# Layer 3 attention: each part of a corner's causal mask written to its own 32 key rows, with 32x32 weights instead of 32x128

**Profiler page.** How to read it: one execution, slowest core, us unless ns; L and a number is a source line. 1 busy time by engine, 2 the same in 40 slices (tenths; PEclk the granted TensorE clock), 3 DMA queues, 4 the chain that set the end, 5 groups by cost and what they waited for, 6 DMA issues and landing times. The chain is left out here.

```text
span 2451.1 us, 41334 instructions
## 1 busy us (share of the span) xinstructions
PE 2028.6 (83%) x14039; PEld 1317.8 (54%) x14039; DVE 1437.9 (59%) x4030; ACT 1187.9 (48%) x2412; POOL 470.0 (19%) x546
## 2 busy tenths in 40 slices
PE   3435998467848999999999999999788248999988
PEld 3223996346834555555555555555477224454557
DVE  4675223532247777777777777777544456777725
ACT  1222553323436666666666666666322312566663
POOL 0164551143420111111110000000045320000000
PEclk9866998768959999999999999999899656999989
DMA  3412662044451000000000000001065323242201
GB/s 128 129 43 92 232 228 81 9 140 155 174 169 23 10 10 9 10 10 10 10 8 1 1 1 1 1 1 53 30 197 192 122 73 110 66 124 66 64 4 35
DMA packets 120233, 173.06 MB, mean 71 GB/s; under 512 B 16136, under 2 KB 79344, under 8 KB 119584
## 3 DMA queue, kind: packets, MB, share of 16 engines
q1 hardware_dynamic: 108016, 141.38, 18.4%
q0 software_dynamic: 11584, 23.91, 2.8%
q10 hardware_dynamic: 432, 5.19, 0.5%
HBM read 68.27 MB, written 45.40 MB: 46 GB/s over the span
## 5 line engine op out<-in xcount | busy, mean ns | idle before, releaser
L1808 ACT ACTIVATE t_p<-t_p,t_low 128x512 f32<-128x512 f32 x512 | 369.3, 721 | 333.4 <-DVE t_low L1879 333.3
L1879 DVE CUSTOM_DVE_ANT_0 t_p<-bank,L_skewed 128x512 f32<-128x512 f32 x512 | 332.6, 687 | 276.9 <-PE bank L1701 276.9
L129 PE MATMUL pair<-ident,t_p 128*128 128x128 f32 x2048 | 279.9, 280 | 0.0
L129 PEld LDWEIGHTS pair<-ident,t_p 128*128 128x128 f32 x2048 | 219.0, 141 | 94.8 <-issue 92.6
L2216 ACT ACTIVATE alibi_p<-pair 128x1024 f32<-128x1024 f32 (+1 forms) x192 | 168.2, 884 | 126.1 <-PE pair L2103 125.7
L1958 POOL COPY t_wide<-t_inverse 128x512 f32<-128x512 f32 x64 | 39.2, 613 | 891.2 <-DVE t_inverse L1895 882.3
L2275 DVE CUSTOM_DVE_ANT_0 alibi_junk<-bank,alibi_later 128x512 bf16<-128x512 f32 (+1 forms) x256 | 150.5, 622 | 67.2 <-PE bank L2115 64.5
L1701 PEld LDWEIGHTS bank<-t_k_hi,t_q_hi 64*128 64x128 f32 x512 | 47.7, 183 | 161.6 <-issue 149.6
L2115 PE MATMUL bank<-alibi_k_aug,alibi_q_aug 32*128 32x512 f32 (+1 forms) x256 | 103.6, 528 | 33.3 <-DMA alibi_k_aug<-aug_k 15.6
L1701 PE MATMUL bank<-t_k_hi,t_q_hi 64*128 64x512 f32 x512 | 127.8, 496 | 3.5 <-DVE t_low L1879 3.2
L1723 PE MATMUL pair<-t_pT,t_v 128*64 128x512 f32 x512 | 123.8, 605 | 1.5 <-DVE t_hT L1902 1.5
(11 more groups left out here) (488 smaller groups left out, 4379.8 us busy)
## 6 DMA issues: line engine op xcount, KB each, us to landing
L0moe_w<-L_packed SPq DMA_DIRECT2D x39, 578.0 KB
L2moe_w<-L_skewed SPq DMA_DIRECT2D x39, 450.0 KB
L1moe_w<-L_packed SPq DMA_DIRECT2D x23, 578.0 KB
alibi_q_aug<-aug_q SPq DMA_DIRECT2D x8, 1024.0 KB, 7.5
alibi_k_aug<-aug_k SPq DMA_DIRECT2D x8, 1024.0 KB, 7.6
L_skewed<-bias_table SPq DMA_DIRECT2D x16, 448.0 KB, 10.3
slots<-g ACTq DMA_DIRECT2D x3, 1690.0 KB, 10.4
L0moe_xs<-slots SPq DMA_DIRECT2D x39, 130.0 KB, 3.2
```

What stands on the lines that cost most here:

```text
L129: last = nc.tensor.transpose(out[0:piece.shape[1], j * P:j * P + piece.shape[0]], piece, ident[0:piece.shape[0], 0:piece.shape[0]])
L1808: nc.scalar.activation(p[:, u % RING, :], p[:, u % RING, :], ACT.Exp, bias=low[:, u % 16:u % 16 + 1], scale=-1.0, accum_out=sums[:, n % 2, ...
L1879: nc.vector.tensor_tensor_reduce(out=p[:, u % RING, :], in0=score_ps[h][:], in1=skewed[:, (n % PAIRS) * 2 + h, start:start + SEQ], scale=- ...
```

**Starting point.**

| | before |
|---|---|
| time, median of 3 runs | 2457.59 us (2449.46 to 2470.22) |
| the profiled execution: its time | 2452.84 us |
| its span in the profile | 2451.1 us |
| TensorE matmuls busy, share of the span | 2028.6 us (83%) |
| TensorE busy from 2100 to 2200 us, granted clock | 94.51 us of 100, 1.00 |
| VectorE, ScalarE busy from 2100 to 2200 us | 75.66 us, 62.44 us |
| the mask matmuls, first and last start | 2054.1 to 2368.6 us, 2048 of them |

**Reference program.**

```python
rel = jnp.abs(pos[:, None] - pos[None, :])
bias = -slopes[:, None, None] * rel[None, :, :]
causal = pos[:, None] >= pos[None, :]
bias = jnp.where(causal[None, :, :], bias, -jnp.inf)
...
scores = jnp.einsum('bhqd,bhkd->bhqk', q, k) * scale
scores = scores + _alibi_bias_causal(l, scores.dtype)[None]
attn = jax.nn.softmax(scores, axis=-1)
out = jnp.einsum('bhqk,bhkd->bhqd', attn, v)
out = out.transpose(0, 2, 1, 3).reshape(b, l, d)
return jnp.einsum('bld,ed->ble', out, Wo) + bo
```

**Modification.** The weights of a part are cut to their 32 non-zero columns, and the output to the 32 partitions of those keys. The moving operand, its width `w` (32, 64, 96 or 128), the number of matmuls, their order and the semaphores are as before. What is no longer added to the other 96 key rows is zero.

```diff
                 for part in range(4):
                     w = 32 * (part + 1)
                     for c, a, e in regions(quad):
                         for r in (2 * half, 2 * half + 1):
-                            ins = nc.tensor.matmul(flip_ps[u % 2][:, r % 2, a:a + w], one[rows(r), part, :], veil[rows(r), part, 0:w],
-                                                   start=False, stop=True, skip_group_check=True)
+                            ins = nc.tensor.matmul(flip_ps[u % 2][rows(part), r % 2, a:a + w], one[rows(r), part, rows(part)],
+                                                   veil[rows(r), part, 0:w], start=False, stop=True, skip_group_check=True)
                 ins.then_inc(flipped, 1)
```

**After the run.** New time over old: 1.0248, so slower.

| | before | after |
|---|---|---|
| time, median of 10 runs | 2458.25 us (2449.46 to 2470.22) | 2524.84 us (2499.64 to 2539.00) |
| ratio to before | | 1.0248 (95% interval 1.0210 to 1.0286) |
| the profiled execution: its time, its span | 2452.84 us, 2451.1 us | 2538.09 us, 2536.4 us |
| mean granted clock over that span | 0.903 | 0.874 |
| from the first to the last exponential of the stage | 314.0 us | 392.0 us |

The change makes the kernel slower: 2.5% by the ratio, about 67 us by the medians. The medians are of all runs, while the ratio compares means and leaves out a run that lies more than 1.5% above the fastest of its kernel, here the one of 2539.00 us. The profiled execution after is one of the longest, so its sizes are at the upper end of what the timed runs show: it is 85 us longer than the one before, 78 us of that in the stage.

The account below looks back on a forecast made before the run. TensorE was taken to bound the kernel. 20 us lost to masks waiting for scores, less 15 us from overlapping parts, plus a few us for shape changes back to the scores, gave 2464 us, range 2438 to 2492.

Parts of the forecast that it names:

- most of the chance on no change: Chances for the whole kernel: within 1% 0.68, slower by over 1% 0.26, faster by over 1% 0.06.
- TensorE sets the pace of the stage: Where the change acts, TensorE is busy 94.5 of 100 us and ScalarE waits 96.3 us for the last mask matmul.
- the four parts would run beside each other: A corner's four mask matmuls overlap: at most 0.11 us per corner pair, perhaps 0.06; 15 us saved over 256 pairs.
- the mask would have to wait for the end of the scores: The changed array shape may hold masks until shortly before the second score matmul ends, losing 0.25 us in such a tick.
- How many ticks pay for it: 51 ticks with a late second score and about 30 with a short first tile: 80 x 0.25 = 20 us lost.
- the way back to the next tick's scores: Shape changes from the masks back to the next tick's scores: a few us added.
- The strongest case for clearly slower: A drain of about 0.2 us in all 192 ticks, 2496 us; slower by over 1% had chance 0.26.

**Why the prediction was wrong.**

The forecast was 2464 us with a range to 2492 and most of the chance on no change. It measured 2524.84 us against 2458.25, 1.0248 (1.0210 to 1.0286). The main cause: the 32x32 masks stand between work of other shapes, so the array's shape changes between scores and masks in every tick, and the masks, which had run beside the scores, now start only as these end. Besides the time that this takes itself (0.097 us per tick at full clock, about 19 us over 192 ticks) it brings the granted clock of the stage down to 1.2 GHz for much longer, 190.7 us in place of 24.6 in the profiled executions. The clock is the larger term: of the 78 us that the stage grew in that pair, about 59. That the shape changes bring both is shown: with the old masks and one 32x32 matmul that adds zeros behind them in every tick the kernel took 2487.19 us, with the same matmul at 32x128 2454.28 us, and the mean clock was 0.886 to 0.900 against 0.901 to 0.909. That it is TensorE's emptiness at a change, rather than the change itself, that lowers the clock is argued and not shown.

- That TensorE sets the pace of the stage was right. After the change ScalarE waited 168.2 us for the masks in 350 us (96.3 us in 270 before), and VectorE 67.9 us for the largest group of scores.
- That the four parts would run beside each other was right, and its size too. Eight masks take 0.25 us where they took 0.33; the forecast had up to 0.11 us and used 0.06. TensorE: Matmul & The Clock Gate of the Trainium skill, in its part on packing small matmuls, says that 32-row and 32-column tiles of the array compose and run side by side; by that rule, the trace agrees, with those 0.08 us. But this is the gain of the masks alone. They had been running beside the scores, and that overlap was worth more.
- That the mask would have to wait for the end of the scores was right. Its first load now comes 0.07 us before that end, where the masks used to start 0.38 us before it on average. TensorEngine Tiling (Array Packing) of the Trainium skill, under Tiling Modes, states that changing the tiling mode, and not just the tile, drains TensorE; the trace agrees. The controlled pair shows it best: one 32x32 matmul added behind the old masks of every tick made 2487.19 us, the same matmul at 32x128 2454.28 us, with 2452.62 us for the kernel before beside them.
- How many ticks pay for it was wrong. The forecast charged 0.25 us in 80 of the 192 ticks, those with a late second score matmul or a short first score tile, less 15 us for the parts' overlap, with a few us for the way back to the next tick's scores: about 6 us. Its reason for leaving out the other 112 was that their masks already began near the scores' end. They didn't: in 77 ticks that ran at full clock both before and after the change, the masks had begun 0.38 us ahead of that end on average, at least 0.25 us ahead in 58 of them (75%, where 80 of 192 are 42%), and 0.10 us ahead in the nearest. At full clock all six kinds of tick, by corners and heads, lost between 0.08 and 0.13 us, the parts' gain included, 0.097 on average: 19 us. The way back is a small part of it, as only in four ticks of 24 do these follow the masks directly; those lost 0.115 us at full clock, the others 0.093.
- The step that failed most is one that wasn't there. The sum had no term for the clock, though the profile before showed a granted clock of 1.00 for 283 us without a break and stretches of 0.50 just ahead of it. All work was priced at the full clock. The same changed kernel took 2499.64 us at a mean clock of 0.888 and 2534.55 us at 0.872, with the same instructions, and at the same places of a batch its ticks took 1.89 us at full clock and 2.92 us at half. With some 11 more matmuls per batch in both kernels the change cost only 45 us (2511.20 against 2465.81), and the clock of the changed kernel was higher, 0.890 to 0.894.
- Whether it was the narrow weights: no. With the masks left at 32x128 and one small 32x32 matmul between scores and masks, the time was 2664.79 us and the stage ran at half clock for 460 us; with 32x64 masks it was 2577.85 us (2540.31 to 2589.93). Both have wider masks than the change and lose more.
- The strongest case for clearly slower, 0.2 us in all ticks and 2496 us, had the right reach, all ticks, with double the size per tick, and would still have been 29 us short, as it too knew no clock.

What stays open: by what the clock falls or recovers at a given moment. With the last batch left as it was before, that batch took 29.5 us, against 45.4 in the change and 27.0 before, as the clock rose to 1.00 after its first 8.6 us. But the time was 2521.98 us, no clear gain on the change in full, and the record doesn't say where the rest went.

**What to carry to other kernels.**

Small matmuls of another shape aren't priced by themselves. Ask what ran beside them in the old shape, on both sides, read that overlap in every kind of tick and not only in the one that waits, and count how often the array's shape changes; one 32x32 matmul more per tick cost 1.1% of this kernel, the same matmul in the shape of its neighbours nothing. If the stage is bound by TensorE and its clock is at 1.00, let the sum have a term for the clock: a saving that adds shape changes can cost several times in clock what they take themselves, here about 59 us beside 19.

**What the runs showed of the hardware that I had not expected.**

- Busy matmuls are no sign of a granted full clock. In the seventh batch of the changed kernel, from 2350 to 2400 us, PE was busy for all 50 us and the clock stood at 0.50.
- The loss by the clock is neither nil nor one for one: 166 us more at half clock went with 59 us. The other engines' work doesn't get longer with it: ScalarE's exponential of 1024 elements took 1027 ns on average in the stage before and 1025 ns after, VectorE's largest over 512 elements 689 ns in both.
- A useless 128x128 matmul of 512 columns, some 11 times per batch, cost next to nothing: with it the kernel before took 2465.81 us (ratio 1.0018, 0.9989 to 1.0047). In the changed kernel, whose clock was unsteady, it went with a higher clock (0.890 to 0.894 in place of 0.872 to 0.888) and 2511.20 us in place of 2524.84; of the time that difference isn't clear of noise.
- A shape change reaches across the overlap of independent work. Masks and scores use different rows of the array and different banks, and in one shape ran beside each other for 0.38 us on average; in two shapes for 0.07 us.
